# Attention scores times decay on VectorE: two operations over two PSUM banks each, in place of four over one

## The chip, the cores and the metric

The kernel runs on one core of one Trainium2 chip. The metric is the device time of one execution in microseconds (us), lower is better. A core has TensorE (matmul, PE in the rows), VectorE (DVE), ScalarE (ACT), GpSimd (POOL), SyncE (SP) and 16 DMA engines. Each engine works through its own list of instructions in order, and the lists are tied by semaphores.

## The reference

One decoder layer over 32 sequences of 128 rows by 128 columns, all in float32. The first part is an attention with 16 heads of width 8, whose scores are multiplied by a decay matrix before the softmax:

```python
scores = jnp.einsum('bhqd,bhkd->bhqk', qh, k_rec) / math.sqrt(d)
decay = jnp.exp(-LAMBDA_DECAY * jnp.abs(t[:, None] - t[None, :]))
scores = scores * decay[None, None, :, :]
attn = jax.nn.softmax(scores, axis=-1)
out = jnp.einsum('bhqk,bhkd->bhqd', attn, v_rec)
```

A layernorm of x plus this follows; then a second attention over the feature axis (a 128 by 128 Gram matrix of each sequence, softmax in blocks of 8), again with a residual and a layernorm; then a mixture of 8 experts, two for each row, with a residual and a last layernorm.

## The kernel before, in words

The sequences (b = 0 to 31) go through a software pipeline written out by hand. One step s of it holds, on each engine, pieces of up to ten different sequences, and the order of the calls in the loop is the order of the instructions on that engine. After the 32 sequences come the experts: 39 tiles of sorted rows with their weights loaded by SyncE, and then the last layernorm. The first expert weights are requested once VectorE has written a small table (`early_experts`, `early_steps`, `early_rows`, in the steps near the end of the pipeline; the last of them writes `srow`).

Of a sequence's first attention:

- `scores` (TensorE, L776) writes the raw scores of 16 heads into four PSUM banks of four heads each: `heads_bank[0]` and `[1]` are the two banks of `ps_s`, `[2]` and `[3]` those of `ps_t`. One semaphore `scored` tells of all four.
- `decayed_scores(b, i)` (VectorE, L1191) multiplies bank i by the decay and writes 128 x 512 numbers into the SBUF tile `sc`. Then `row_max` (L1202) takes the maximum of eight heads at a time. ScalarE (`exp_heads`, L1025, and `exp_half`, L1031) and GpSimd (`shift`, L508) make the exponentials.
- `trans_p(b, i)` (TensorE, L783) transposes them, and writes into bank i. So it must wait until the decayed scores of the next sequence have been read out of that bank (`decayq[i]`). `copy_p` (ScalarE, pT) takes the transposed heads out, and `mix` and `mix_sums` (L793, L802) make the attention output.
- `sums` (L1208, rinv) and `heads` (L1213, attT) on VectorE finish it, `project` on TensorE (L680) follows, `stats1`, `aggr1` and `shift1` (nm, L1228) prepare the first layernorm, and `norm1` on ScalarE (x, L1043) does it.

Of the second attention: `gram_of` (TensorE, L728) makes the Gram matrix, `masked_gram` (VectorE, gm, L1235) masks it, and waits for the router's logits of another sequence too (L738, which waits for ScalarE's copy xfT); `gram_max` (gmax, L1242), `gram_exp` (ScalarE, gex, L1059), `gram_inv` (VectorE, gsum, L1246), `second_weights` (ScalarE, gA, L1036), `second_out` (TensorE, L718), and `second_sum` (L761), whose semaphore `x_out` releases `own_rank` (VectorE, base_row, L1316) and `stats2`. `norm2` (VectorE, xall, L1273) ends the second layernorm of the sequence.

Of the kernel before, what the change touches and what calls it, by code (L numbers as in the profile page):

```python
# [26 lines left out]
ALU = mybir.AluOpType  # L27
# [3 lines left out]
P = 128  # L31
# [5 lines left out]
def decoder_layer(nc, x, ctx_in, W_q, W_k, W_v, W_o, W_down, W_upk, W_upv, xWv, xbv, xWo, xbo,  # L37
                  ln_g, ln_b, router, eg, eb, W1, b1, W2, b2, Wo, bo, out):
    B, S, D = x.shape
# [3 lines left out]
    DL = W_down.shape[1]  # L43
    HALF = H // 2
    E, _, HID = W1.shape
    CH = HID // P

# [32 lines left out]
    with ExitStack() as es:  # L80
        def sb(name, shape, dt=F32):
            return es.enter_context(nc.sbuf_tensor(name, shape, dt))

        def sem(name):
            return es.enter_context(nc.semaphore(name))
# [10 lines left out]
        decay = sb("decay", [P, P])  # L96
# [25 lines left out]
        sc = sb("sc", [P, 4, HALF, S])  # L122
# [31 lines left out]
        ps_s = es.enter_context(nc.psum_tensor("ps_s", [P, 2, 4, S], F32))  # L154
        ps_t = es.enter_context(nc.psum_tensor("ps_t", [P, 2, 512], F32))
        ps_a = es.enter_context(nc.psum_tensor("ps_a", [P, 512], F32))
        ps_m = es.enter_context(nc.psum_tensor("ps_m", [P, 3, 4, P], F32))
        heads_bank = [ps_s[:, 0], ps_s[:, 1]] + [ps_t[:, k, :].rearrange("p (j s) -> p j s", j=4) for k in range(2)]
# [18 lines left out]
        scored = sem("scored"); decayed = sem("decayed"); maxed0 = sem("maxed0"); maxed1 = sem("maxed1")  # L177
        shifted = sem("shifted"); exped0 = sem("exped0"); exped1 = sem("exped1")
        p_trans = [sem(f"p_trans{i}") for i in range(4)]; pT_ready = [sem(f"pT_ready{i}") for i in range(4)]
        mixed = sem("mixed"); decayq = [sem(f"decayed{i}") for i in range(4)]  # L180
        sums_inv = sem("sums_inv"); attT_ready = sem("attT_ready"); projected = sem("projected")
        stat1 = sem("stat1"); mean1 = sem("mean1"); eps1 = sem("eps1"); rstd1 = sem("rstd1"); x1_ready = sem("x1_ready"); x1b_ready = sem("x1b_ready")
        c_trans = sem("c_trans"); cT_ready = sem("cT_ready"); vp_done = sem("vp_done"); vpT_ready = sem("vpT_ready")
# [12 lines left out]
        def before(eng, s, v):  # L196
            if v > 0:
                eng.wait_ge(s, v)
# [4 lines left out]
        def ever(b):  # L203
            return 0 <= b < B

        def upto(eng, s, b):

            before(eng, s, min(b, B - 1) + 1)
# [8 lines left out]
        def spreads(b):  # L217

            return len(range(AT_ONCE + (b - AT_ONCE) % 2, b, 2))
# [66 lines left out]
        with nc.Block() as block:  # L286
# [345 lines left out]
            def _(pe):  # L632
# [132 lines left out]
                def scores(b):  # L765
                    pe.wait_ge(q_ready, b + 1)
                    if b < AT_ONCE:
                        pe.wait_ge(k_made, b + 1)
                    else:
                        pe.wait_ge(k_spread[b % 2], 16 * (spreads(b) + 1))  # L770
                    for i in range(GRP):
                        before(pe, pT_ready[i], b - 1)
                        if b == 1:
                            pe.wait_ge(decayq[i], 1)
                        rows = slice(32 * i, 32 * i + 32)
                        mm = pe.matmul(heads_bank[i], qT[rows, b % 3, :], kbd[rows, b % 3, :, :], start=True, stop=True)  # L776
                    mm.then_inc(scored, 1)

                def trans_p(b, i):
                    pe.wait_ge((exped0, exped1)[i // 2], b + 1)  # L780
                    upto(pe, decayq[i], b + 1)
                    for j in range(4):
                        mm = pe.transpose(heads_bank[i][:, j, :], sc[:, 2 * (b % 2) + i // 2, 4 * (i % 2) + j, :], ident[:, :])  # L783
                    mm.then_inc(p_trans[i], 1)
# [385 lines left out]
            def _(dve):  # L1170
# [13 lines left out]
                dve.wait_ge(su_v, 5)  # L1184
                dve.wait_ge(cst, 10)

                def decayed_scores(b, i):
                    dve.wait_ge(scored, b + 1)
                    before(dve, p_trans[i], b - 1)
                    j = 4 * (i % 2)  # L1190
                    dve.tensor_tensor(sc[:, 2 * (b % 2) + i // 2, j:j + 4, :], heads_bank[i],  # L1191
                                      decay[:, :].unsqueeze(1).to_broadcast([P, 4, S]), ALU.mult).then_inc(decayq[i], 1)

                def row_max(b, half):
                    slot = 2 * (b % 2) + half
                    dve.wait_ge(decayq[2 * half], b + 1)
                    dve.wait_ge(decayq[2 * half + 1], b + 1)
                    if half == 0:
                        before(dve, exped0, b - 1)
                    else:  # L1200
                        before(dve, shifted, b - 1)
                    dve.tensor_reduce(rowmax[:, slot, :], sc[:, slot], AX.X, ALU.max,  # L1202
                                      negate=True).then_inc((maxed0, maxed1)[half], 1)
# [11 lines left out]
                def stats1(b):  # L1215
                    dve.wait_ge(projected, b + 1)
                    before(dve, mean1, b)
                    dve.bn_stats(st1[:, :], m0a).then_inc(stat1, 1)

                def aggr1(b):  # L1220
                    dve.wait_ge(stat1, b + 1)
                    before(dve, nm1_ready, b)
                    dve.bn_aggr(mv1[:, :], st1[:, :]).then_inc(mean1, 1)
# [15 lines left out]
                def gram_max(b):  # L1239
                    dve.wait_ge(gm_ready, b + 1)  # L1240
                    before(dve, gexp, b)
                    dve.tensor_reduce(gmax[:, :], gm[:, :], AX.X, ALU.max, negate=True).then_inc(gmax_ready, 1)  # L1242

                def gram_inv(b):
                    dve.wait_ge(gexp, b + 1)
                    dve.reciprocal(gsum[:, :], gsum[:, :]).then_inc(ginv, 1)  # L1246

                def stats2(b):
                    dve.wait_ge(x_out, b + 1)
                    upto(dve, ranked, b - 3)  # L1250
                    before(dve, mean2, b)
                    dve.bn_stats(st2[:, :], m2a).then_inc(stat2, 1)
# [23 lines left out]
                def stats4(b):  # L1276
                    dve.wait_ge(xf_ready, b + 1)
                    before(dve, mean4, b)
                    dve.bn_stats(st4[:, :], xf[:, b % 2, :]).then_inc(stat4, 1)

                def aggr4(b):
                    dve.wait_ge(stat4, b + 1)
                    before(dve, nm_ready, b)
                    dve.bn_aggr(mv4[:, :], st4[:, :]).then_inc(mean4, 1)
# [12 lines left out]
                def best_index(b):  # L1297
                    dve.wait_ge(top_ready, b + 1)
                    dve.max_index(experts(xhat, b), top[:, b, :], m2c).then_inc(logits_read, 1)

                def one_hot(b):
                    dve.wait_ge(logits_read, b + 1)
                    before(dve, both_ready, b - 1)
                    if b == 0:
                        dve.wait_ge(rcst, 19)
                    dve.tensor_tensor(oh[:, b % 2, :, :], iota_e[:, :].unsqueeze(1).to_broadcast([P, 2, E]),
                                      experts(xhat, b)[:, 0:2].unsqueeze(2).to_broadcast([P, 2, E]),
                                      ALU.is_equal).then_inc(oh_ready, 1)
# [243 lines left out]

                for s in range(first_step, B):
                    if ever(s - 2): gram_max(s - 2)
                    if ever(s + 1): decayed_scores(s + 1, 2)
                    if ever(s - 5): best_index(s - 5)
                    if ever(s - 2): gram_inv(s - 2)
                    if ever(s - 5): one_hot(s - 5)
                    if ever(s + 1): decayed_scores(s + 1, 3)
                    if ever(s - 1): stats1(s - 1)  # L1560
                    if ever(s - 4): stats4(s - 4)
                    if ever(s - 1): aggr1(s - 1)
                    if ever(s + 1): row_max(s + 1, 0)
                    if ever(s - 4): aggr4(s - 4)
                    if ever(s - 6): row_of(s - 6)
                    if s - 5 == EARLY: early_counts()
                    if ever(s - 5): own_rank(s - 5)
                    if ever(s - 2): stats2(s - 2)
                    if ever(s - 2): aggr2(s - 2)
                    if ever(s - 1): shift1(s - 1)  # L1570
                    if ever(s + 1): row_max(s + 1, 1)
                    if ever(s - 2): centred(s - 2)
                    if s == B - 1: take_rows(0)
                    if ever(s): sums(s)
                    if ever(s - 2): norm2(s - 2)
                    if ever(s + 2): decayed_scores(s + 2, 0)
                    if ever(s - 4): shift4(s - 4)
                    if ever(s): heads(s)
                    if s - 5 == EARLY: early_tiles()
                    if s - 6 == EARLY: early_experts(); early_steps()  # L1580
                    if s - 7 == EARLY: early_rows()
                    if ever(s - 1) and s < B - 1: masked_gram(s - 1)
                    if ever(s + 2): decayed_scores(s + 2, 1)
                    if ever(s - 4) and s < B - 1: best(s - 4)
                for i in range(TILES + 2):
                    expert_step(i)
# [49 lines left out]
```

## Time and profile before

| what | us |
|---|---|
| median of 3 runs | 579.54 (577.62 to 580.62) |
| the profiled execution | 580.02 |
| its span in the trace | 578.3 |
| PE busy in the span | 526.7 (91%) |
| DVE busy | 481.8 (83%) |
| ACT busy | 419.0 (72%) |
| POOL busy | 370.2 (64%) |

The page of the profile divides the span into engines, waits and groups of like instructions. Over the first 300 us (the pipeline of sequences) PE, DVE and ACT are all busy nine tenths of the time or more; after that (the experts) they are less so. Busy shares say little here, so the rows below are mainly those of one step of the pipeline.

### The profile page before, as it was taken

The numbers are of one execution on the slowest core, as the hardware profiler recorded it, in microseconds if no ns is written. First come the engines' busy times: TensorE is split into PE (matmuls) and PEld (weight loads), VectorE is DVE, ScalarE is ACT, GpSimd is POOL, SyncE is SP. The second block draws the span as 40 slices with busy tenths as digits, with TensorE's granted clock in tenths as the row PEclk, the third lists the DMA queues.
The fourth block names the chain that finished last, engine by engine and source line by source line (L and its number), as shares of the span: only waits on it lengthen the run. The fifth ranks groups of instructions, "written<-read, shape, count | busy, mean of one in ns | idle before, by whom it ended". The sixth has DMA issues, their size and how long they took to land.

```text
span 578.3 us, 17958 instructions
## 1 busy us (share of the span) xinstructions
PE 526.7 (91%) x5148; PEld 441.3 (76%) x5148; DVE 481.8 (83%) x1548; ACT 419.0 (72%) x1179; POOL 370.2 (64%) x708
## 2 busy tenths in 40 slices
PE   5899999999999999999887988979999999999395
PEld 3677788787787787877676877868998888888295
DVE  2799999999999999999976878899888878878253
ACT  3799999899899899998777644554667666675034
POOL 5345588888988888888786646753445343443254
PEclk9999999999999999999989989999999999999689
DMA  4512223232421312211025545554656666664373
GB/s 114 141 48 68 44 52 91 55 88 60 119 63 58 92 56 86 59 56 58 23 67 150 156 140 158 166 162 154 204 170 204 205 187 192 200 203 152 104 265 92
DMA packets 78933, 68.83 MB, mean 119 GB/s; under 512 B 17092, under 2 KB 60804, under 8 KB 78836
## 3 DMA queue, kind: packets, MB, share of 16 engines
q1 hardware_dynamic: 74180, 58.38, 35.3%
q0 software_dynamic: 4320, 9.15, 4.7%
q8 instruction: 44, 0.72, 0.5%
q14 instruction: 53, 0.43, 0.2%
q10 hardware_dynamic: 336, 0.15, 0.1%
HBM read 52.85 MB, written 14.80 MB: 117 GB/s over the span
## 4 chain that ended last, share of the span: by engine, by line
PE 24%; DVE 10%; issue 6%; ACT 5%; DMA 4%; POOL 1%; SPq 1%; ACTq 0%; POOLq 0%; DVEq 0%
PE ps_m L843 6%; DVE hid L1468 4%; PE ps_s L823 4%; PE ps_s L825 3%; ACT sil L1090 3%; PE ps_t L823 3%; PE ps_t L825 3%; DMA w1t<-in_L_ffn_W_dram 2%; DVE x2c L1460 1%; DMA expert_out<-yt,dest 1%; DVE hid L1472 1%; PE ps_a L857 1%; DMA g<-expert_out 1%; POOL expert_in L555 0%; PE ps_m L944 0%
## 5 line engine op out<-in xcount | busy, mean ns | idle before, releaser
L843 PEld LDWEIGHTS ps_m<-wot,hid 128*128 128x128 f32 x568 | 84.4, 193 | 19.8 <-DVE hid L1472 8.1
L584 POOL DMA_INDIRECT expert_out<-yt,dest x71 | 71.0, 1000 | 43.0 <-issue 22.7
L843 PE MATMUL ps_m<-wot,hid 128*128 128x128 f32 x568 | 91.7, 281 | 6.3 <-DVE yt L1479 3.4
L1025 ACT ACTIVATE sc<-sc,rowmax 128x128 f32<-128x128 f32 x256 | 77.9, 390 | 0.2 <-DVE rowmax L1202 0.2
L1202 DVE TENSOR_REDUCE rowmax<-sc 128x8 f32<-128x1024 f32 x64 | 76.9, 1204 | 0.3 <-issue 0.3
L555 POOL DMA_INDIRECT expert_in<-xhat,pos x64 | 65.5, 1023 | 16.0 <-issue 14.8
L1083 ACT ACTIVATE x2c<-ps_s,prt 128x256 f32<-128x256 f32 (+1 forms) x78 | 35.5, 455 | 53.3 <-PE ps_s L825 52.2
L508 POOL TENSOR_TENSOR sc<-sc,rowmax 128x1024 f32<-128x1024 f32 x32 | 60.7, 1897 | 8.4 <-DVE rowmax L1202 8.3
L1083 ACT ACTIVATE x2c<-ps_t,prt 128x256 f32<-128x256 f32 (+1 forms) x78 | 35.3, 453 | 33.5 <-PE ps_t L825 32.1
L823 PE MATMUL ps_s<-xg,w2t 128*128 128x256 f32 (+1 forms) x156 | 47.2, 385 | 7.8 <-DVE hid L1468 6.2
L574 POOL COPY bot<-bo_rows 128x128 f32 x39 | 11.8, 303 | 60.4 <-DVE yt L1479 60.4
L823 PE MATMUL ps_t<-xg,w2t 128*128 128x256 f32 (+1 forms) x156 | 45.5, 374 | 4.8 <-DVE hid L1468 4.8
L1191 DVE TENSOR_TENSOR sc<-ps_s,decay 128x512 f32<-128x512 f32 x64 | 43.4, 680 | 5.1 <-PE ps_t L776 4.8
L1090 ACT ACTIVATE sil<-x2c 128x512 f32<-128x512 f32 (+1 forms) x78 | 45.6, 584 | 1.2 <-DVE x2c L1460 1.1
L1468 DVE SCALAR_TENSOR_TENSOR hid<-ps_t,prt,sil 128x256 f32<-128x256 f32 (+1 forms) x78 | 32.3, 455 | 16.2 <-ACT sil L1090 15.6
L825 PE MATMUL ps_s<-xg,w1t 128*128 128x256 f32 (+1 forms) x156 | 43.9, 364 | 0.0
L825 PE MATMUL ps_t<-xg,w1t 128*128 128x256 f32 (+1 forms) x156 | 43.9, 364 | 0.0
L1468 DVE SCALAR_TENSOR_TENSOR hid<-ps_s,prt,sil 128x256 f32<-128x256 f32 (+1 forms) x78 | 32.3, 455 | 13.9 <-ACT sil L1090 13.1
L1191 DVE TENSOR_TENSOR sc<-ps_t,decay 128x512 f32<-128x512 f32 x64 | 43.4, 682 | 0.0
L783 PE MATMUL ps_s<-ident,sc 128*128 128x128 f32 x256 | 39.6, 280 | 1.1 <-DVE sc L1191 1.0
L783 PE MATMUL ps_t<-ident,sc 128*128 128x128 f32 x256 | 38.9, 277 | 0.0
L949 ACT ACTIVATE pT<-ps_s 128x512 f32<-128x512 f32 x64 | 37.6, 587 | 0.8 <-PE ps_s L783 0.8
(283 smaller groups left out, 1569.7 us busy)
## 6 DMA issues: line engine op xcount, KB each, us to landing
w2t<-in_L_ffn_W_dram SPq DMA_DIRECT2D x39, 256.0 KB
w1t<-in_L_ffn_W_dram SPq DMA_DIRECT2D x39, 256.0 KB
wot<-in_L_ffn_Wo_dram SPq DMA_DIRECT2D x39, 256.0 KB
kbd<-key_image SPq DMA_DIRECT2D x29, 256.0 KB
xst<-expert_in SPq DMA_DIRECT2D x32, 137.0 KB, 2.2
g<-expert_out SPq DMA_DIRECT2D x7, 512.0 KB, 8.9
call<-in_ctx_dram SPq DMA_DIRECT2D x8, 256.0 KB, 6.5
out_dram<-xall SPq DMA_DIRECT2D x16, 128.0 KB, 1.9
```

The lines of the kernel that those rows point to most:

```text
L555: pool.indirect_dma_start(xs_dram[:, :], bass.IndirectOffsetOnAxis(ap=pos[:, b, k:k + 1], axis=0), xhat[:, b, :], None).then_inc(scattered ...
L584: pool.indirect_dma_start(ys_dram[:, :], bass.IndirectOffsetOnAxis(ap=dest[:, n, a:a + 1], axis=0), yt[:, par, a, :], None).then_inc(y_out ...
L783: mm = pe.transpose(heads_bank[i][:, j, :], sc[:, 2 * (b % 2) + i // 2, 4 * (i % 2) + j, :], ident[:, :])
L823: pe.matmul(ps_x2[c][:, 0:w], w2t[:, par, P * c:P * c + P], xg[:, par, 0:w], start=True, stop=True)
L825: pe.matmul(ps_x1[c][:, 0:w], w1t[:, par, P * c:P * c + P], xg[:, par, 0:w], start=True, stop=True).then_inc(up, 1)
L843: mm = pe.matmul(ps_y(i)[:, a * P:(a + 1) * P], hid[:, par, c, a * P:(a + 1) * P], wot[:, par, c, :], start=(c == 0 and a == 0), stop=(c = ...
L1025: done = act.activation(sc[:, slot, h, :], sc[:, slot, h, :], ACT.Exp, bias=rowmax[:, slot, h:h + 1])
L1083: act.activation(x2c[:, c, 0:w], ps_x2[c][:, 0:w], ACT.Identity, bias=prt[:, i % 3, 2 + CH + c:3 + CH + c]).then_inc(biased, 1)
L1090: act.activation(sil[:, 2 * h:2 * h + 2, 0:w], x2c[:, 2 * h:2 * h + 2, 0:w], ACT.Silu).then_inc(silued, 1)
L1191: dve.tensor_tensor(sc[:, 2 * (b % 2) + i // 2, j:j + 4, :], heads_bank[i], decay[:, :].unsqueeze(1).to_broadcast([P, 4, S]), ALU.mult).th ...
L1202: dve.tensor_reduce(rowmax[:, slot, :], sc[:, slot], AX.X, ALU.max, negate=True).then_inc((maxed0, maxed1)[half], 1)
L1468: dve.scalar_tensor_tensor(out=hid[:, par, c, 0:w], in0=ps_x1[c][:, 0:w], scalar=prt[:, i % 3, 2 + c:3 + c], in1=sil[:, c, 0:w], op0=ALU.a ...
```

## The change

`decayed_scores(b, half)` now takes two neighbouring banks at once, as one operation with 128 x 1024 numbers in and out, so that there are two of them for a sequence in place of four. The semaphore that tells TensorE that a bank was read is one for each half. In the order of VectorE's list the operation of banks 0 and 1 stands where that of bank 0 stood, and the one of banks 2 and 3 where that of bank 2 stood; the places of banks 1 and 3 are gone.

```diff
-                def decayed_scores(b, i):
+                def decayed_scores(b, half):
+
                     dve.wait_ge(scored, b + 1)
-                    before(dve, p_trans[i], b - 1)
-                    j = 4 * (i % 2)
-                    dve.tensor_tensor(sc[:, 2 * (b % 2) + i // 2, j:j + 4, :], heads_bank[i],
-                                      decay[:, :].unsqueeze(1).to_broadcast([P, 4, S]), ALU.mult).then_inc(decayq[i], 1)
+                    before(dve, p_trans[2 * half], b - 1)
+                    before(dve, p_trans[2 * half + 1], b - 1)
+                    two = ps_s[:, :, :, :].rearrange("p k j s -> p (k j) s") if half == 0 else \
+                        ps_t[:, :, :].rearrange("p k (j s) -> p (k j) s", s=S)
+                    dve.tensor_tensor(sc[:, 2 * (b % 2) + half], two,
+                                      decay[:, :].unsqueeze(1).to_broadcast([P, HALF, S]), ALU.mult).then_inc(decayq[half], 1)
```

```diff
                 def trans_p(b, i):
                     pe.wait_ge((exped0, exped1)[i // 2], b + 1)
-                    upto(pe, decayq[i], b + 1)
+                    upto(pe, decayq[i // 2], b + 1)
```

```diff
                 for s in range(first_step, B):
                     if ever(s - 2): gram_max(s - 2)
-                    if ever(s + 1): decayed_scores(s + 1, 2)
+                    if ever(s + 1): decayed_scores(s + 1, 1)
                     if ever(s - 5): best_index(s - 5)
                     if ever(s - 2): gram_inv(s - 2)
                     if ever(s - 5): one_hot(s - 5)
-                    if ever(s + 1): decayed_scores(s + 1, 3)
...
                     if ever(s - 1) and s < B - 1: masked_gram(s - 1)
-                    if ever(s + 2): decayed_scores(s + 2, 1)
                     if ever(s - 4) and s < B - 1: best(s - 4)
```

VectorE's list in a full step of the pipeline, from `norm2` (xall) on, before:

```order
L1273 TENSOR_SCALAR xall<-ps_m,mv,rs 128x128
L1191 TENSOR_TENSOR sc<-ps_s,decay 128x512
L1289 SCALAR_TENSOR_TENSOR nm<-mv,rs 128x1
L1213 TENSOR_TENSOR attT<-ps_a,rinv 128x128
L1235 SCALAR_TENSOR_TENSOR gm<-ps_m,blkneg 128x128
L1191 TENSOR_TENSOR sc<-ps_s,decay 128x512
L1295 MAX top<-ps_m 128x8
L1242 TENSOR_REDUCE gmax<-gm 128x1
L1191 TENSOR_TENSOR sc<-ps_t,decay 128x512
L1299 MAX_INDEX xhat<-top,ps_m 128x8
L1246 RECIPROCAL gsum<-gsum 128x1
L1306 TENSOR_TENSOR oh<-iota_e,xhat 128x16
```

The same stretch of VectorE's list with the change:

```order
L1275 TENSOR_SCALAR xall<-ps_m,mv,rs 128x128
L1194 TENSOR_TENSOR sc<-ps_s,decay 128x1024
L1291 SCALAR_TENSOR_TENSOR nm<-mv,rs 128x1
L1215 TENSOR_TENSOR attT<-ps_a,rinv 128x128
L1237 SCALAR_TENSOR_TENSOR gm<-ps_m,blkneg 128x128
L1297 MAX top<-ps_m 128x8
L1244 TENSOR_REDUCE gmax<-gm 128x1
L1194 TENSOR_TENSOR sc<-ps_t,decay 128x1024
L1301 MAX_INDEX xhat<-top,ps_m 128x8
L1248 RECIPROCAL gsum<-gsum 128x1
L1308 TENSOR_TENSOR oh<-iota_e,xhat 128x16
```

Bank 1's work has moved from behind gm to before nm, attT and gm; bank 3's work, which stood behind oh, has moved to before gsum. The other place where it matters is the step in which VectorE also plans the first experts (`early_experts` and `early_steps`, begun to cnt); before:

```order
L1191 TENSOR_TENSOR sc<-ps_s,decay 128x512
L1289 SCALAR_TENSOR_TENSOR nm<-mv,rs 128x1
L1213 TENSOR_TENSOR attT<-ps_a,rinv 128x128
L1349 TENSOR_TENSOR begun<-base,tile_no 128x15x8
L1351 TENSOR_REDUCE ecol<-begun 128x15
L1352 TENSOR_SCALAR ecol<-ecol 128x15
L1353 CAST texp<-ecol 1x15
L1357 TENSOR_SCALAR lowest<-base 128x8
L1358 SCALAR_TENSOR_TENSOR lowest<-iota_e,lowest 128x8
L1360 TENSOR_TENSOR cnt<-lowest 128x7
L1361 COPY cnt<-lowest 128x1
L1235 SCALAR_TENSOR_TENSOR gm<-ps_m,blkneg 128x128
```

Here too the operation at the head of the stretch becomes one of 128 x 1024, and the one that followed gm is no longer there. The lists of TensorE, ScalarE, GpSimd and SyncE are the same before and after.

## Rows read from the trace of the kernel before

**Rows 1.** The page, costliest groups: count, busy us, mean ns, idle before.

```profile
L1191 DVE TENSOR_TENSOR sc<-ps_s,decay 128x512 f32<-128x512 f32 x64 | 43.4, 680 | 5.1 <-PE ps_t L776 4.8
```

**Rows 2.** Timeline of VectorE over one full step: start us, duration us.

```profile
211.61 0.31 DVE L1273 TENSOR_SCALAR xall<-ps_m,mv,rs 128x128 f32<-128x128 f32 x1
211.84 0.68 DVE L1191 TENSOR_TENSOR sc<-ps_s,decay 128x512 f32<-128x512 f32 x1
212.44 0.20 DVE L1289 SCALAR_TENSOR_TENSOR nm<-mv,rs 128x1 f32<-128x1 f32 x1
212.56 0.28 DVE L1213 TENSOR_TENSOR attT<-ps_a,rinv 128x128 f32<-128x128 f32 x1
213.02 0.29 DVE L1235 SCALAR_TENSOR_TENSOR gm<-ps_m,blkneg 128x128 f32<-128x128 f32 x1 [0.19 <-issue]
213.23 0.68 DVE L1191 TENSOR_TENSOR sc<-ps_s,decay 128x512 f32<-128x512 f32 x1
...
213.91 0.27 DVE L1242 TENSOR_REDUCE gmax<-gm 128x1 f32<-128x128 f32 x1
214.10 0.68 DVE L1191 TENSOR_TENSOR sc<-ps_t,decay 128x512 f32<-128x512 f32 x1
...
214.84 0.14 DVE L1246 RECIPROCAL gsum<-gsum 128x1 f32<-128x1 f32 x1
...
216.13 1.19 DVE L1202 TENSOR_REDUCE rowmax<-sc 128x8 f32<-128x1024 f32 x1
217.24 0.17 DVE L1284 BATCH_NORM_AGGREGATE mv<-st 128x2 f32<-128x6 f32 x1
...
217.43 0.15 DVE L1316 TENSOR_TENSOR base_row<-ps_m,own 1x8 f32<-1x8 f32 x1
...
218.03 0.14 DVE L1228 SCALAR_TENSOR_TENSOR nm<-mv,rs 128x1 f32<-128x1 f32 x1
...
220.41 0.31 DVE L1273 TENSOR_SCALAR xall<-ps_m,mv,rs 128x128 f32<-128x128 f32 x1
```

**Rows 3.** Waits of VectorE from 60 to 260 us: us in total, times, longest.

```profile
DVE gm L1235 <- issue: 5.0, 21, 0.7
DVE base_row L1316 <- issue: 0.4, 1, 0.4
```

**Rows 4.** Timeline of ScalarE in the same step.

```profile
212.16 0.27 ACT L949 ACTIVATE xfT<-ps_m 128x128 f32<-128x128 f32 x1
...
214.03 0.28 ACT L949 ACTIVATE qT<-ps_m 128x128 f32<-128x128 f32 x1
214.21 0.40 ACT L1059 ACTIVATE gex<-gm,gmax 128x128 f32<-128x128 f32 x1
...
215.09 0.39 ACT L1036 ACTIVATE gA<-gex,gsum 128x128 f32<-128x128 f32 x1
...
218.26 0.46 ACT L1043 ACTIVATE x<-ps_m,nm,rs 128x128 f32<-128x128 f32 x1 [0.60 <-issue]
```

**Rows 5.** Timeline of TensorE in the same step (PEld is the load of weights).

```profile
212.57 0.36 PE L738 MATMUL ps_m<-router_w,xfT 128*128 128x8 f32 x2
...
215.70 0.30 PEld L718 LDWEIGHTS ps_m<-vpT,gA 128*128 128x128 f32 x2
...
216.95 0.39 PE L761 MATMUL ps_m<-x1b,ident 128*128 128x128 f32 x2
```

**Rows 6.** Timeline of VectorE in a step five steps later.

```profile
256.09 0.31 DVE L1273 TENSOR_SCALAR xall<-ps_m,mv,rs 128x128 f32<-128x128 f32 x1
...
256.91 0.15 DVE L1289 SCALAR_TENSOR_TENSOR nm<-mv,rs 128x1 f32<-128x1 f32 x1
256.98 0.28 DVE L1213 TENSOR_TENSOR attT<-ps_a,rinv 128x128 f32<-128x128 f32 x1
```

**Rows 7.** Timeline of ScalarE in the step behind the planning.

```profile
288.39 0.40 ACT L1059 ACTIVATE gex<-gm,gmax 128x128 f32<-128x128 f32 x1 [2.00 <-DVE gmax L1242]
```

**Rows 8.** The chain that ended last: start us, us, what.

```profile
296.59 0.21 DVE srow L1369
...
300.72 3.23 DMA w1t<-in_L_ffn_W_dram
```

More of the change, by code:

```diff
@@ L179, in decoder_layer @@
         p_trans = [sem(f"p_trans{i}") for i in range(4)]; pT_ready = [sem(f"pT_ready{i}") for i in range(4)]
-        mixed = sem("mixed"); decayq = [sem(f"decayed{i}") for i in range(4)]
+        mixed = sem("mixed"); decayq = [sem(f"decayed{half}") for half in range(2)]
         sums_inv = sem("sums_inv"); attT_ready = sem("attT_ready"); projected = sem("projected")
@@ L773, in scores @@
                         if b == 1:
-                            pe.wait_ge(decayq[i], 1)
+                            pe.wait_ge(decayq[i // 2], 1)
                         rows = slice(32 * i, 32 * i + 32)
@@ L1185, in _ @@
                 dve.wait_ge(cst, 10)
-                def decayed_scores(b, i):
+                def decayed_scores(b, half):
                     dve.wait_ge(scored, b + 1)
-                    before(dve, p_trans[i], b - 1)
-                    j = 4 * (i % 2)
-                    dve.tensor_tensor(sc[:, 2 * (b % 2) + i // 2, j:j + 4, :], heads_bank[i],
-                                      decay[:, :].unsqueeze(1).to_broadcast([P, 4, S]), ALU.mult).then_inc(decayq[i], 1)
+                    before(dve, p_trans[2 * half], b - 1)
[4 more added lines that the diff above has]
+                                      decay[:, :].unsqueeze(1).to_broadcast([P, HALF, S]), ALU.mult).then_inc(decayq[half], 1)
                 def row_max(b, half):
                     slot = 2 * (b % 2) + half
-                    dve.wait_ge(decayq[2 * half], b + 1)
-                    dve.wait_ge(decayq[2 * half + 1], b + 1)
+                    dve.wait_ge(decayq[half], b + 1)
                     if half == 0:
```

## The prediction

> **What bounds the kernel now.** I read the page first: the changed operation costs 680 ns for 512 columns, 64 times for each of two tiles [rows 1], 86.8 us of VectorE in all, all of it in the pipeline of sequences. The waits come next. Between 60 and 260 us VectorE hardly waits at all: 5.0 us for gm in 21 waits, one wait of 0.4 at base_row [rows 3]. From these two views alone VectorE is the bound, and anything taken from it is time. The timeline of one step says something finer, and the forecast rests on that.
>
> A full step lasts 8.80 us, from xall at 211.61 to xall at 220.41 [rows 2]. Follow in it who is released by whom:
>
> - VectorE's gm starts 0.09 after the end of TensorE's L738 (212.57 + 0.36 = 212.93, gm at 213.02) [rows 2, 5], and has 0.19 of idle time ahead of it. L738 starts 0.14 after ScalarE's xfT ends (212.16 + 0.27 = 212.43) [rows 4, 5]. So the idle time is ScalarE's doing.
> - gmax ends at 214.18, gex starts at 214.21: released by VectorE. But qT starts 0.18 before gex [rows 2, 4], and such a copy occupies ScalarE for about 0.16 (it lasts 0.28, and rows of ScalarE overlap by some 0.1). So gex can come forward by 0.02 at most.
> - gA starts 0.88 behind gex, by ScalarE's own work between them; TensorE's load for L718 starts 0.61 behind gA (0.22 behind its end) [rows 4, 5].
> - L761 ends at 217.34, 1.64 behind the start of that load, and base_row starts 0.09 later [rows 2, 5]. It is TensorE that releases VectorE here. From base_row VectorE runs without a gap to nm (0.60) and on to the next xall (2.98 in all), and nm's end at 218.17 releases ScalarE's x at 218.26, after ScalarE was idle for 0.60 [rows 2, 4].
>
> So a step is a ring through three engines: xall, gm, gmax (VectorE), gex, gA (ScalarE), L718 to L761 (TensorE), base_row to xall (VectorE). Of VectorE's list only two stretches lie on this ring: xall to gmax, and base_row to xall. What stands between gmax and base_row is beside it, unless it makes gsum late, because gA waits for gsum too. gsum ends at 214.98 and gA starts at 215.09 [rows 2, 4]: a slack of 0.11, less a latency of about 0.03 as from gmax to gex.
>
> **What the change does to the step.** First the price of the new operation, which the trace of before doesn't have. The 512 column one stands 0.60 from start to start (211.84 to 212.44), of a duration of 0.68. The 128 column attT lasts 0.28, so a column costs (0.68 - 0.28) / 384 = 1.04 ns, and 512 more cost 0.53: duration 1.21, start to start 1.13. The bounds: the 128 x 1024 rowmax, read from SBUF, stands 1.11 from the next row [rows 2]; and if nothing is saved by joining, 2 x 0.60 = 1.20. I take 1.13, since it comes from the same operation on PSUM. VectorE's work falls by 2 x 0.07 = 0.14 for each sequence, 32 x 0.14 = 4.5 us in all.
>
> Now the order. The joined operation of banks 0 and 1 starts at 211.84. Then nm comes at 212.97, attT 0.12 later as in this step, or 0.07 later as in the step at 256.91 [rows 6]; gm 0.20 behind attT (0.28 less the overlap of 0.08), at 213.24 to 213.29. That is 0.22 to 0.27 later than before, and L738 has long been there, so the idle 0.19 ahead of gm is filled. gmax used to stand 0.89 behind gm with bank 1's 0.60 between them, and now stands 0.29 behind: 213.53 to 213.58, some 0.35 earlier. This frees gex, but only by the 0.02 that qT allows. The second joined operation starts 0.19 behind gmax. gsum stood 0.74 behind the start of bank 2's operation (214.10 to 214.84), and now stands 0.74 - 0.60 + 1.13 = 1.27 behind it. So gsum starts at 214.99 to 215.04, ends 0.14 later, and gA can start 0.03 behind that, at 215.16 to 215.21, against 215.09. The load for L718, L761, base_row and everything up to the next xall move with it. **A step becomes 0.07 to 0.12 longer, I take 0.10.** The work taken away from bank 3's old place is beside the ring: VectorE arrives at base_row about 0.35 to 0.4 earlier (0.60 less the 0.15 to 0.20 by which gsum is late) and waits there for L761. TensorE's other waits keep their cover. The transposes of bank 0 need the joined operation's end, 213.05, and came only after L738 and three further products; those of bank 2 need 213.77 + 1.21 = 214.98, and stand directly before L718's load at 215.70.
>
> The count: 27 steps have gA and a normal planning load, 27 x 0.10 = 2.7 us. Two steps have the planning work between attT and gm. There ScalarE's gex is idle for up to 2.00 us before it and is released by gmax [rows 7]. Before, gA stood 0.30 + 0.88 = 1.18 behind the start of gmax; now it stands 0.19 + 1.27 + 0.14 + 0.03 = 1.63 behind it, and gmax comes 0.07 earlier: 0.38 later for each of the two, 0.8 us. Against it: not all steps take 8.80. From 211.61 to 256.09 five steps take 8.90 each [rows 2, 6], so that the five hold 0.5 us of stalls. A stall of VectorE at base_row such as the one of 0.4 [rows 3] disappears in the new slack. I give 0.5 back for these. The first expert's weights are loaded after srow, which VectorE writes at the end of this stretch, and the chain runs through that load [rows 8], so nothing later catches the delay up. **Sum: 2.7 + 0.8 - 0.5 = +3.0 us.** The profiled execution would be 580.02 + 3.0 = 583.0, 0.5 above the median of the runs shown; on the median 579.54 it is 582.5. I forecast 582.4.
>
> The Trainium skill speaks against this sign. "VectorE: DVE Perf Modes", section on the TRN2 errata, says that a large tile pays the fixed cost once and many small ones pay it each time, and recommends tiles of 512 elements or more. "Vector Engine (DVE) Microarchitecture Reference", section on measured stream behaviour, puts that cost at about 75 ns an instruction after overlap; the trace's 0.60 for 512 columns of 1.04 ns leaves 0.07, so they agree. By these pages alone the estimate would be 64 x 75 ns = 4.8 us faster. They price an instruction, not the place at which it stands.
>
> **The rivals.**
>
> - *Faster, VectorE sets the pace.* If what ends last at each step were VectorE's own list, the saved 0.14 would count in full, 32 x 0.14 = 4.5 us: 575.0. If the idle time ahead of gm (5.0 us in 21 waits) came back as well, 570. For it speak VectorE's almost gapless list and the pages above. Against it: base_row is released by L761, and gex could start only 0.02 earlier. It decides if gsum's row comes out 0.07 or more earlier than I have it and TensorE and ScalarE have slack that I don't see. Chance 0.13.
> - *No change.* The latency from gsum to gA or the fixed parts are a little smaller, and stalls of the other engines cover the 0.10, as VectorE now has slack behind oh. -1 to +1 us: 579.5. Chance 0.22.
> - *A dearer operation.* If crossing into a second bank costs as much as a second instruction, start to start is 1.20. Both operations are ahead of gsum, so a step is 0.14 longer still: 29 x 0.14 = 4.1 us more, 586.5. Nothing in the trace reads two banks in one row, so it is open. Chance 0.12.
> - *Forecast.* gsum is late by what I worked out, +1.5 to +5 us: 581 to 584.5. Chance 0.53, about half of it on either side of +2.9 us.
>
> **How the numbers follow.** A measurement of this kernel can tell about 0.5%, 2.9 us, from no change. Slower by more: the dearer operation 0.12 and about half of the forecast, 0.28, together 0.40. Within: the other half, 0.25, no change 0.22, 0.47. Faster: 0.13. The range 577 to 587 takes in no change and the dearer operation, and leaves out the rival with the full gain (0.10 of it) and a tail above.
>
> **What would show it.** In the trace after, the L1194 rows should last 1.21, and stand 1.13 from the next. gm should have no idle time ahead of it. gmax should come about 1.95 behind xall in place of 2.30, while gex stays 2.6 behind xall, now released by qT. gA should start 0.03 behind gsum's end, and a normal step should take 8.87 to 8.92. The waits should show a new one of about 0.4 at base_row in nearly every step, put down to TensorE's L761 or L752. If instead a step takes 8.65 to 8.75, the ring isn't what I read, and VectorE was the bound; if a step takes 9.0 or more, the price of the operation is wrong. The forecast would also be wrong if the planning steps, where gmax releases gex, shortened rather than lengthened.

## The result and the profile after

The changed kernel took **583.03 us**, the median of 5 runs (581.79 to 583.18), against 579.54 us for the kernel before in 5 runs beside it (577.62 to 580.62): a ratio of 1.006, 95% interval 1.0037 to 1.0082. It is slower by 0.6%, just above what can be told from no change. Run once more (e7 below), it gave 1.0061 (1.0039 to 1.0084). The profiled execution of after took 581.79 us, with a span of 580.1; that of before took 580.02. This pair happens to lie only 1.8 apart, while the medians lie 3.5 apart.

The page of after gives the price of the operation that the trace before could not show. Columns: count, busy us, mean ns, idle before.

```profile
L1194 DVE TENSOR_TENSOR sc<-ps_s,decay 128x1024 f32<-128x1024 f32 x32 | 38.8, 1214 | 4.5 <-PE ps_t L776 4.3
L1194 DVE TENSOR_TENSOR sc<-ps_t,decay 128x1024 f32<-128x1024 f32 x32 | 38.8, 1214 | 0.0
```

A joined operation lasts 1214 ns, two of before 2 x 680 [rows 1]. VectorE has been relieved as intended: 77.6 us in place of 86.8 by durations, and by starts, which is what counts, 1.13 each in place of 1.20. Reading over two PSUM banks costs nothing extra: the 512 further columns take 534 ns, 1.04 ns each, as between 128 and 512 columns before.

The timeline of VectorE over one step of after (start us, duration us), to be laid beside [rows 2]:

```profile
213.26 0.31 DVE L1275 TENSOR_SCALAR xall<-ps_m,mv,rs 128x128 f32<-128x128 f32 x1
213.49 1.21 DVE L1194 TENSOR_TENSOR sc<-ps_s,decay 128x1024 f32<-128x1024 f32 x1
214.62 0.15 DVE L1291 SCALAR_TENSOR_TENSOR nm<-mv,rs 128x1 f32<-128x1 f32 x1
214.69 0.28 DVE L1215 TENSOR_TENSOR attT<-ps_a,rinv 128x128 f32<-128x128 f32 x1
214.89 0.28 DVE L1237 SCALAR_TENSOR_TENSOR gm<-ps_m,blkneg 128x128 f32<-128x128 f32 x1
...
215.20 0.29 DVE L1244 TENSOR_REDUCE gmax<-gm 128x1 f32<-128x128 f32 x1
215.40 1.22 DVE L1194 TENSOR_TENSOR sc<-ps_t,decay 128x1024 f32<-128x1024 f32 x1
...
216.68 0.14 DVE L1248 RECIPROCAL gsum<-gsum 128x1 f32<-128x1 f32 x1
...
219.22 0.15 DVE L1318 TENSOR_TENSOR base_row<-ps_m,own 1x8 f32<-1x8 f32 x1 [0.30 <-issue]
...
222.16 0.31 DVE L1275 TENSOR_SCALAR xall<-ps_m,mv,rs 128x128 f32<-128x128 f32 x1
```

ScalarE in the same step, beside [rows 4]:

```profile
215.76 0.28 ACT L949 ACTIVATE qT<-ps_m 128x128 f32<-128x128 f32 x1
215.92 0.41 ACT L1059 ACTIVATE gex<-gm,gmax 128x128 f32<-128x128 f32 x1
...
216.86 0.40 ACT L1036 ACTIVATE gA<-gex,gsum 128x128 f32<-128x128 f32 x1
```

And the waits of VectorE from 60 to 260 us (us in total, times, longest), beside [rows 3]:

```profile
DVE base_row L1318 <- issue: 11.3, 22, 0.6
```

Read them by what stands behind xall. gm has come from +1.41 to +1.63, without idle time ahead of it. gmax has gone forward from +2.30 to +1.94, but gex stands 0.16 behind qT, as close as ScalarE's own work lets it, at +2.66 against +2.60. gsum has gone back from +3.23 to +3.42, and gA, 0.04 behind gsum's end, from +3.48 to +3.60. The step takes 8.90 instead of 8.80. The slack that VectorE won all lies ahead of base_row: 11.3 us of waiting in 22 steps where there was one wait of 0.4. A wait is 0.51 on average: about 0.14 of work saved, the 0.24 that used to stand ahead of gm, and the 0.10 by which the step is longer. The engine has less to do and waits more, and the kernel is slower.

### The profile page after: what moved, and what is told of

It reads as the page before. It is cut to its first block, busy times and chain, and to the rows that moved or that the text cites. A ratio compares the mean times of both kernels' runs of the same rounds, so it can differ in the third digit from the quotient of the medians.

```text
span 580.1 us, 17830 instructions
## 1 busy us (share of the span) xinstructions
PE 527.3 (91%) x5148; PEld 440.3 (76%) x5148; DVE 475.9 (82%) x1484; ACT 421.3 (73%) x1179; POOL 369.9 (64%) x708
## 4 chain that ended last, share of the span: by engine, by line
PE 56%; ACT 14%; DVE 13%; issue 11%; DMA 4%; SPq 1%; POOL 0%; ACTq 0%; DVEq 0%; POOLq 0%
ACT sc L1025 6%; PE ps_m L843 6%; PE ps_t L783 5%; PE ps_s L823 5%; PE ps_s L783 5%; DVE hid L1470 4%; PE ps_s L825 4%; ACT sil L1090 3%; PE ps_t L823 3%; PE ps_t L825 3%; PE ps_m L698 2%; DMA w1t<-in_L_ffn_W_dram 2%; PE ps_m L718 2%; PE ps_m L680 2%; PE ps_a L793 2%
## 5 line engine op out<-in xcount | busy, mean ns | idle before, releaser
L508 POOL TENSOR_TENSOR sc<-sc,rowmax 128x1024 f32<-128x1024 f32 x32 | 60.7, 1897 | 7.7 <-DVE rowmax L1204 7.6
L823 PE MATMUL ps_s<-xg,w2t 128*128 128x256 f32 (+1 forms) x156 | 48.2, 392 | 7.7 <-DVE hid L1470 6.6
L823 PE MATMUL ps_t<-xg,w2t 128*128 128x256 f32 (+1 forms) x156 | 45.5, 374 | 3.5 <-DVE hid L1470 3.4
L1470 DVE SCALAR_TENSOR_TENSOR hid<-ps_s,prt,sil 128x256 f32<-128x256 f32 (+1 forms) x78 | 32.3, 455 | 13.6 <-ACT sil L1090 13.1
L1194 DVE TENSOR_TENSOR sc<-ps_s,decay 128x1024 f32<-128x1024 f32 x32 | 38.8, 1214 | 4.5 <-PE ps_t L776 4.3
L783 PE MATMUL ps_t<-ident,sc 128*128 128x128 f32 x256 | 39.0, 277 | 2.3 <-DVE sc L1194 2.3
L783 PE MATMUL ps_s<-ident,sc 128*128 128x128 f32 x256 | 39.0, 277 | 0.1
L1194 DVE TENSOR_TENSOR sc<-ps_t,decay 128x1024 f32<-128x1024 f32 x32 | 38.8, 1214 | 0.0
```

The source lines that it names most:

```text
L823: pe.matmul(ps_x2[c][:, 0:w], w2t[:, par, P * c:P * c + P], xg[:, par, 0:w], start=True, stop=True)
L1194: dve.tensor_tensor(sc[:, 2 * (b % 2) + half], two, decay[:, :].unsqueeze(1).to_broadcast([P, HALF, S]), ALU.mult).then_inc(decayq[half], 1)
L1470: dve.scalar_tensor_tensor(out=hid[:, par, c, 0:w], in0=ps_x1[c][:, 0:w], scalar=prt[:, i % 3, 2 + c:3 + c], in1=sil[:, c, 0:w], op0=ALU.a ...
```

## The experiments

Each was timed in 5 rounds against the kernel before on the same chip. My theory: the time goes by when gsum, and with it gA, comes out in each step. The rivals were a dear operation over two banks and a bound by VectorE's own list, and later GpSimd.

**One half joined at a time.** Banks 0 and 1 only, and banks 2 and 3 only.

```diff
# e1_half0_joined, against before
-                    if ever(s + 2): decayed_scores(s + 2, 0)
+                    if ever(s + 2): decayed_two(s + 2, 0)
...
-                    if ever(s + 2): decayed_scores(s + 2, 1)
# e2_half1_joined, against before
-                    if ever(s + 1): decayed_scores(s + 1, 2)
+                    if ever(s + 1): decayed_two(s + 1, 1)
...
-                    if ever(s + 1): decayed_scores(s + 1, 3)
```

> Only banks 0 and 1 are joined, at bank 0's old place; banks 2 and 3 keep their own operations at their old places. Ring theory (gsum's place on VectorE sets when gA starts, and with it the step): gm comes 0.22 later, gmax 0.35 earlier, bank 2's operation is only 0.60 long again, so gsum starts 3.1 behind xall, held by gex and no longer by VectorE, and gA starts 3.46 to 3.48 behind xall, released by ScalarE. A step is 8.78 to 8.80, as before; the planning steps gain 0.07 each. 578.5 to 579.5 us. Rival A (the joined operation itself or its two-bank wait costs the time): half of the loss stays, 581.3. Rival B (VectorE's total work sets the pace): half of its saving shows, 577.

> Only banks 2 and 3 are joined, at bank 2's old place; banks 0 and 1 keep their own operations at their old places. Ring theory: gmax stays at 2.30 behind xall, the joined operation starts at 2.49, gsum at 3.77, gA at 3.95 against 3.48 before, so a step is 0.47 longer, 9.27; over 29 steps +13.6, 593 us, more than three times the loss of the whole change. Rival A: half of the loss, 581.3. Rival B: 577.

Measured: the first 576.60 us against 578.99, ratio 0.9954 (0.9933 to 0.9975). **It beats both kernels.** The second 590.64, ratio 1.0199 (1.0164 to 1.0234). The timeline of VectorE and ScalarE in one step of the first:

```profile
201.56 0.31 DVE L1282 TENSOR_SCALAR xall<-ps_m,mv,rs 128x128 f32<-128x128 f32 x1
...
203.50 0.28 DVE L1251 TENSOR_REDUCE gmax<-gm 128x1 f32<-128x128 f32 x1
203.70 0.68 DVE L1200 TENSOR_TENSOR sc<-ps_t,decay 128x512 f32<-128x512 f32 x1
...
204.66 0.16 DVE L1255 RECIPROCAL gsum<-gsum 128x1 f32<-128x1 f32 x1
...
204.11 0.42 ACT L1059 ACTIVATE gex<-gm,gmax 128x128 f32<-128x128 f32 x1
...
204.97 0.43 ACT L1036 ACTIVATE gA<-gex,gsum 128x128 f32<-128x128 f32 x1
```

and in one step of the second:

```profile
210.50 0.32 DVE L1282 TENSOR_SCALAR xall<-ps_m,mv,rs 128x128 f32<-128x128 f32 x1
...
212.83 0.27 DVE L1251 TENSOR_REDUCE gmax<-gm 128x1 f32<-128x128 f32 x1
...
214.29 0.14 DVE L1255 RECIPROCAL gsum<-gsum 128x1 f32<-128x1 f32 x1
...
214.47 0.40 ACT L1036 ACTIVATE gA<-gex,gsum 128x128 f32<-128x128 f32 x1 [0.34 <-DVE gsum L1255]
```

In the first, gsum stands at +3.10 and gA at +3.41, behind gex alone; in the second they stand at +3.79 and +3.97, and ScalarE visibly waits for gsum. Undisturbed steps take 8.78 and 9.27 (the two shown, with a short stall further on, 8.86 and 9.35): gA is 0.07 earlier and 0.49 later than before, steps 0.02 shorter and 0.47 longer. Both kernels hold 32 joined operations and give VectorE the same relief, but lie 14 us apart, so the place of the joined operation and not its price decides. The rivals of a dear operation and of a bound by VectorE's list fall here. The second was 11.7 us slower against 13.6 expected. The first was about 2 us better than expected: over the 19 steps from xall 95.65 to 263.64 its mean is 8.84, against 8.91 before (95.91 to 265.15), a difference larger than the 0.02 of an undisturbed step. It has fewer stalls. I took this for VectorE's new slack, which keeps stalls elsewhere from delaying the step. That is not shown: the change has more slack, and its mean of 9.00 is 0.10 above its undisturbed step, as the 8.91 before is 0.11 above 8.80.

**The order without the joining.** The kernel before, with each pair of operations side by side where the joined one would stand.

```diff
# e4_order_only, against before
                     if ever(s + 1): decayed_scores(s + 1, 2)
+                    if ever(s + 1): decayed_scores(s + 1, 3)
...
-                    if ever(s + 1): decayed_scores(s + 1, 3)
...
                     if ever(s + 2): decayed_scores(s + 2, 0)
+                    if ever(s + 2): decayed_scores(s + 2, 1)
...
-                    if ever(s + 2): decayed_scores(s + 2, 1)
```

> Four operations over one bank each as before, but standing at the two places of the change: banks 0 and 1 where bank 0 stood, banks 2 and 3 where bank 2 stood. Ring theory: everything ahead of gsum is 0.14 longer than in the changed kernel, gA at 3.71 behind xall, a step 9.02 to 9.04; 586 to 587 us. So the order alone costs 7 us and the joining gives 4 of them back. Rival A (the joined operation is what costs): at most the time before, 579.5. Rival B (VectorE's work sets the pace): 579.5.

Measured: 585.57, ratio 1.0104 (1.0071 to 1.0137). Its timeline of VectorE shows a pair as one row of two:

```profile
227.73 1.28 DVE L1191 TENSOR_TENSOR sc<-ps_t,decay 128x512 f32<-128x512 f32 x2
229.08 0.14 DVE L1246 RECIPROCAL gsum<-gsum 128x1 f32<-128x1 f32 x1
```

From the start of the pair to gsum it is 1.35, where the joined operation has 1.28: joining is worth 0.07 on each. **So the change is two things: an order that costs 6.6 us (585.57 - 578.99), and a joining that gives back some 3 of them** (the change was timed beside other runs of the kernel before; by the undisturbed steps, 9.06 against 8.90, it would be 0.16 a step). The two pages of the Trainium skill quoted in the prediction price the second alone. With its sign they are right, and the 0.07 for each instruction is what the 75 ns of "Vector Engine (DVE) Microarchitecture Reference", section on measured stream behaviour, says. The advice of "VectorE: DVE Perf Modes", section on the TRN2 errata, is given for operations that read SBUF, and here the scores come from PSUM and only the decay from SBUF.

**gsum ahead of best_index.** In the changed kernel, gsum is put directly behind the joined operation.

```diff
# e3_gsum_first, against after
                     if ever(s + 1): decayed_scores(s + 1, 1)
-                    if ever(s - 5): best_index(s - 5)
                     if ever(s - 2): gram_inv(s - 2)
+                    if ever(s - 5): best_index(s - 5)
```

> The changed kernel with gsum put ahead of the router's index search on VectorE, so that only the joined operation stands between gmax and gsum. The index search occupied 0.15. Ring theory: gsum starts 3.27 behind xall in place of 3.42, gA can start at 3.45 and is then held by ScalarE's own row at 3.46; a step is 8.76 to 8.80 in place of 8.90. 579 to 580 us: the whole loss goes, with nothing else changed. Rival A: 583 as the changed kernel. Rival B: 583, since VectorE's work is the same.

Measured: 581.49, ratio 1.0053 (1.003 to 1.0076), less of a gain than my theory has it. gsum did come 0.15 earlier, but gA by 0.09 in the step shown below and by 0.04 in the median step from 60 to 260 us (+3.56 against +3.60), and at the last xall ahead of the planning steps e3 had won 0.9 of the 2.3 us (275.81; the change 276.72, before 274.46). GpSimd, ScalarE and VectorE in one step of it:

```profile
149.93 0.32 DVE L1275 TENSOR_SCALAR xall<-ps_m,mv,rs 128x128 f32<-128x128 f32 x1
...
153.21 0.15 DVE L1248 RECIPROCAL gsum<-gsum 128x1 f32<-128x1 f32 x1
153.54 0.17 DVE L1308 TENSOR_TENSOR oh<-iota_e,xhat 128x16 f32<-128x16 f32 x1
...
149.12 1.90 POOL L508 TENSOR_TENSOR sc<-sc,rowmax 128x1024 f32<-128x1024 f32 x1
...
153.80 0.20 POOL L534 TENSOR_TENSOR both<-oh 128x8 f32<-128x8 f32 x1 [0.26 <-DVE oh L1308]
...
151.05 1.06 ACT L1031 ACTIVATE sc<-sc 128x1024 f32<-128x1024 f32 x1
152.57 0.41 ACT L1059 ACTIVATE gex<-gm,gmax 128x128 f32<-128x128 f32 x1
...
153.44 0.42 ACT L1036 ACTIVATE gA<-gex,gsum 128x128 f32<-128x128 f32 x1
```

gA is now held by gex (153.44 - 152.57 = 0.87, ScalarE's own work), and gex came late because ScalarE's exponential of the scores (L1031) waited for GpSimd's shift (L508, end 151.02). GpSimd itself waits 0.26 for oh, which VectorE makes late. There is a second ring, through GpSimd, that the reading before the change had not found: oh, both (L534), GpSimd's work up to the shift of the scores, ScalarE's exponential, gex. In the kernel before its lateness was hidden; gsum's lateness hid it in the change.

That ring isn't the whole of it. Behind the planning steps e3 was 2.4 us ahead of the change (xall 296.55 against 298.96). Its first expert product came no earlier. TensorE in the change, and in e3:

```profile
307.12 0.67 PE L823 MATMUL ps_s<-xg,w2t 128*128 128x256 f32 x2 [0.21 <-DMA w1t<-in_L_ffn_W_dram]
```

```profile
307.07 0.70 PE L823 MATMUL ps_s<-xg,w2t 128*128 128x256 f32 x2 [1.67 <-DMA w1t<-in_L_ffn_W_dram]
```

SyncE requested w1t 1.81 behind w2t in e3 (304.09 and 302.28), and 0.43 behind it in the change (304.14 and 303.71). Why isn't settled. So in the profiled execution the start of the experts took back what e3 had won.

**Both rings opened, and one alone.** GpSimd takes both (`choices`) later, so that it needn't wait for oh.

```diff
# e5_gsum_first_choices_later, against e3; e6_choices_later_alone, against after
-                    if ever(s - 5) and s < B: choices(s - 5)
                     if ever(s - 2): biased_sum(s - 2)
+                    if ever(s - 5) and s < B: choices(s - 5)
```

> The changed kernel with gsum ahead of the index search, and on GpSimd the counting of choices (L534, which waits for VectorE's oh) behind the biased sum (L517) in place of ahead of it. Second-ring theory (what was left of the loss in the run before is GpSimd: oh is late, L534 waits for it, shift and exp_half move with it, and so qT, gex and gA): L534's wait of 0.26 goes, exp_half falls back from 1.12 to 1.04 behind xall, gex to 2.56, gA to 3.43 to 3.46; a step 8.78 to 8.80 and 577.5 to 579 us. Rival (the rest of the loss is elsewhere, in the joined operation or in the planning steps): 581.5 as without the move.

> The changed kernel with only the move on GpSimd (the counting of choices behind the biased sum); gsum stays where the change has it. Ring theory: gsum at 3.43 behind xall still holds gA at 3.60, so a step stays at 8.90 and the time at that of the changed kernel, 582 to 583 us, though L534's wait is gone. Rival (GpSimd's wait alone makes the loss): 578 to 579 us.

> The changed kernel once more, on the chip of these runs, for comparison: 582 to 583 us by every theory.

Measured: e5 580.59, ratio 1.0026 (1.0008 to 1.0045); e6 582.63, ratio 1.0065 (1.004 to 1.0091); the change again 582.68. GpSimd's wait alone, then, is worth nothing while gsum holds gA. With both opened, GpSimd and ScalarE in one step of e5 (its xall at 202.49) are

```profile
206.65 0.20 POOL L534 TENSOR_TENSOR both<-oh 128x8 f32<-128x8 f32 x1
...
205.07 0.42 ACT L1059 ACTIVATE gex<-gm,gmax 128x128 f32<-128x128 f32 x1
...
205.96 0.41 ACT L1036 ACTIVATE gA<-gex,gsum 128x128 f32<-128x128 f32 x1
```

with no wait at L534 and gA back at +3.47, as before. At the last xall ahead of the planning steps e5 stood at 274.63, the kernel before at 274.46 and the change at 276.72: the loss of the normal steps was gone. Yet the total was 2 us above its kernel before, and my expectation for it was missed. What was left had to lie behind 274 us.

**The planning steps.** There, in the change, the timeline of TensorE (the last item: what it waited for) reads

```profile
292.15 0.63 PE L783 MATMUL ps_t<-ident,sc 128*128 128x128 f32 x4 [1.51 <-DVE sc L1194]
...
294.73 1.94 PE L793 MATMUL ps_a<-pT,vpad 128*32 128x128 f32 x32
296.43 1.57 PE L802 MATMUL ps_a<-pT,pick 128*32 128x128 f32 x32
```

with VectorE behind it at

```profile
286.73 0.31 DVE L1275 TENSOR_SCALAR xall<-ps_m,mv,rs 128x128 f32<-128x128 f32 x1
...
292.07 0.14 DVE L1248 RECIPROCAL gsum<-gsum 128x1 f32<-128x1 f32 x1
...
298.08 0.96 DVE L1210 RECIPROCAL rinv<-ps_a 128x128 f32<-128x128 f32 x1 [1.03 <-PE ps_a L802]
298.96 0.31 DVE L1275 TENSOR_SCALAR xall<-ps_m,mv,rs 128x128 f32<-128x128 f32 x1
```

The same work of TensorE in the kernel before:

```profile
288.24 0.63 PE L783 MATMUL ps_s<-ident,sc 128*128 128x128 f32 x4 [1.03 <-DVE sc L1191]
...
291.44 1.08 PE L793 MATMUL ps_a<-pT,vpad 128*32 128x128 f32 x32
292.34 1.06 PE L802 MATMUL ps_a<-pT,pick 128*32 128x128 f32 x32
```

The windows of 2 us show TensorE's granted clock (busy us and instructions of PE, PEld, DVE, ACT and POOL, then the clock, DMA share, GB/s). After:

```profile
290.00:292.00 2.00, 0.65 (x6) 0.45 (x4) 1.81 (x7) 0.98 (x3) 0.33 (x1) 1.00 0.12 39
292.00:294.00 2.00, 1.73 (x13) 1.55 (x14) 2.00 (x11) 1.75 (x5) 1.47 (x6) 1.00 0.00 0
294.00:296.00 2.00, 2.00 (x28) 1.69 (x31) 1.18 (x8) 1.11 (x4) 1.84 (x6) 0.52 0.01 4
296.00:298.00 2.00, 2.00 (x49) 1.68 (x38) 1.05 (x2) 2.00 (x8) 1.83 (x3) 0.63 0.00 0
```

From 290 to 292 TensorE worked 0.65 of 2 us, waiting for the joined operation. From 294 to 298 the granted clock was 0.52 and 0.63, most of the time at the lower level of 1.2 GHz, and the two products of L793 and L802 took 3.27 from start to end (294.73 to 298.00) in place of 1.96 (291.44 to 293.40): 1.31 us, and VectorE waited for them. The Trainium skill, "TensorE: Matmul & The Clock Gate", Part 1, says that a block sets the array's clock by how busy the array has been recently, down to 1.2 GHz; the trace agrees as far as the order of events goes, and e3 below shows a like wait with no fall.

The size is seen by laying the kernels side by side, two planning steps together, xall to xall. Before 20.12 (274.46 to 294.58), after 22.24 (276.72 to 298.96), the change again 22.23, e6 22.49, e5 22.44, but e3 **20.74** (275.81 to 296.55). e3 has a wait of 1.45 at L783 as well, but its clock stayed at 1.00 there, and its L793 and L802 took 1.08 and 1.06. So without the fall the two steps cost 0.6 more than before (0.9 with e3's gain of 0.15 in each given back), and with it 2.1. Of the change's 2.1 the first step has 0.37 (9.64 before, 10.01 after) and the second 1.75 (10.48 and 12.23).

**The step behind them takes half of it back.** It takes 10.30 before and 9.19 in the change, 1.11 less. VectorE and GpSimd in the kernel before, right behind xall at 294.58:

```profile
294.81 0.79 DVE L1289 SCALAR_TENSOR_TENSOR nm<-mv,rs 128x1 f32<-128x1 f32 x1
```

```profile
293.69 1.90 POOL L508 TENSOR_TENSOR sc<-sc,rowmax 128x1024 f32<-128x1024 f32 x1
```

This nm ends with GpSimd's shift (295.60 and 295.59). In e3 the same nm lasts 1.00 and ends at 297.78, the shift at 297.77. In the change it comes after the shift, at 299.19, and lasts 0.15. That is 0.64 of the 1.11. The rest lies where TensorE's clock was at 1.2 GHz in the kernel before, from 297 to 300 (four products of L783 take 1.06 there and 0.60 in the change). Over all three steps the change costs 1.0 more than before (31.42 against 30.42). e3, with the full clock throughout and gsum 0.15 earlier in each of two steps, costs 0.6 (30.99). The slow products, then, cost next to nothing by the end of the third step.

Then I tried to take VectorE's planning work out of its place between attT and gm, to behind oh and one step later.

```diff
# e8_plan_moved, against after; e9_plan_moved_all, against e5
+                    if s - 6 == EARLY: early_tiles()
+                    if s - 7 == EARLY: early_experts(); early_steps()
                     if ever(s - 1): stats1(s - 1)
...
-                    if s - 5 == EARLY: early_tiles()
-                    if s - 6 == EARLY: early_experts(); early_steps()
```

> The changed kernel with the planning of the experts (early_tiles, early_experts, early_steps) moved from ahead of gm to behind one_hot of the next step, where VectorE waits 0.65 for L761 anyway. Theory: the planning delayed gm, gmax, the joined operation of banks 2 and 3 and with it the transposes of bank 2, for which TensorE stood idle 1.5 us; now it costs only what exceeds the wait, 1.29 - 0.65 and 1.85 - 0.65, 1.8 us in place of the 4.4 us that the two steps now exceed two of 8.90, and TensorE's clock has no idle time to fall after. 2.6 us less than the changed kernel: 580.0. Normal steps stay at 8.90. Rival (the planning steps lose no more than the 0.8 us of the prediction): at most 0.8 less, 582.

> The same move of the planning in the kernel with gsum ahead of the index search and the counting of choices behind the biased sum. Steps of 8.8 to 8.9 as there, and 2.6 us less than its 580.6: 578, as fast as before the change or a little faster. This would account for the whole loss: gsum's place, GpSimd's wait for oh, and the planning steps. Rival (something else of the joined operation remains): 580 or more.

Measured: e8 581.96, ratio 1.0053 (1.0037 to 1.0069), 0.7 less than the change beside it by the medians and 0.5 by the ratios, within the noise, where 2.6 was expected: a miss. Its two steps took 20.90, but the fall of the clock moved behind them, and the third step took 10.71 in place of 9.19, so that the first expert product came at 307.14 (307.12 in the change). Windows of e8 and e9:

```profile
296.00:302.00 6.00, 4.46 (x21) 4.09 (x21) 5.32 (x23) 5.33 (x17) 4.97 (x8) 0.58 0.13 30
```

```profile
296.00:302.00 6.00, 5.57 (x25) 5.42 (x26) 4.06 (x22) 4.70 (x13) 4.97 (x10) 0.50 0.20 51
```

e9, with all three moves, took 578.13 against 578.78, ratio 0.9982 (0.9969 to 0.9994): as expected, the whole loss is gone although its clock is low there too, and the change's joined operations are all in. It is still no better than joining half 0 alone.

## Why the prediction was right, point by point

The delay of the change grows along the profiled pair like this (us):

| where | before | after | later by |
|---|---|---|---|
| xall, a first full step | 95.91 | 96.36 | 0.45 |
| last xall of a normal step | 265.15 | 267.39 | 2.24 |
| xall ahead of the planning steps | 274.46 | 276.72 | 2.26 |
| xall behind them | 294.58 | 298.96 | 4.38 |
| srow | 296.59 | 300.25 | 3.66 |
| first expert product (L823) | 303.99 | 307.12 | 3.13 |
| first yt, the result of an expert tile | 319.5 | 323.3 | 3.8 |
| last yt | 539.2 | 542.2 | 3.0 |
| end of the span | 578.3 | 580.1 | 1.8 |

- **The ring.** It is what the prediction said, shown by e1 against e2: equal work, 14 us apart. A step follows gA's row within 0.05 in all four orders (gA +0.12, -0.07, +0.49 and, in e4, +0.25; step +0.10, -0.02, +0.47, +0.26).
- **The price of the operation.** Forecast 1.21 long and 1.13 from start to start; measured 1.214 and 1.13. The dearer rival is out.
- **gm, gmax, gex.** Forecast 0.22 to 0.27 later, 0.35 earlier, no earlier than qT allows; measured 0.22, 0.36, and 0.06 later. That gex can't use an early gmax held. The sign doesn't hang on it alone, though: gex and ScalarE's own work would allow gA at +3.54, and gsum held it to +3.60.
- **gsum and gA.** Forecast 0.15 to 0.20 and 0.07 to 0.12 later; measured 0.19 and 0.12. The step was forecast at 8.87 to 8.92, and took 8.90.
- **The wait at base_row.** Forecast 0.4 in nearly every step, put down to L761 or L752; measured 11.3 / 22 = 0.51, in 22 steps. VectorE arrives 0.60 - 0.19 = 0.41 earlier, and L761, which the forecast left where it was, comes 0.12 later. The view puts it down to "issue", so I had its name wrong.
- **The normal steps.** Forecast +2.7, less 0.5. Measured 2.24 at xall 267.39. The sum of 2.2 fits, its parts less well. The 19 steps from xall 96 on brought 1.79, or 0.094 each, so that stalls gave back about 0.1 there and not 0.5. And 0.45 was there at xall 96 already, 0.33 of it at the very first xall (43.18 and 43.51).
- **The planning steps: right by luck.** "I give ... 0.8 us" was the lateness of gsum alone, 0.38 for each, and gA did come 0.47 and 0.37 later. The first of the two steps is longer by 0.37 as forecast, the second by 1.75. The prediction hadn't priced the 1.31 us of products at 1.2 GHz, which stand in both executions of the change that were profiled. TensorE's wait of 1.51 for bank 2's scores alone was no extra cost: e3 has it too (1.45).
- **"Nothing later catches the delay up" was wrong.** The third step gave back 0.64 at nm, and more where the clock was low in the kernel before (its window from 296 to 302 shows 0.72) and not after 298 in the change. From xall 276.72 to the first expert product the delay grew by 3.13 - 2.26 = 0.87. The 0.8 holds there because a loss and a return, neither of them in the sum, nearly cancel.
- **The sum.** +3.0 forecast, +3.5 measured by the medians, and 3.1 at the first expert in the profiled pair. Behind it the delay goes to 3.8 and back to 3.0, and the spans end 1.8 apart; the second profile of the change ends 4.1 behind the kernel before. In the tail from 536 to 560 the granted clock is 0.72 before, 0.79 after and 0.72 in the second profile. So the ends scatter by 2 us from execution to execution, and the agreement of the sum to 0.5 is partly luck.
- **The Trainium skill's rules on instruction size**, as the prediction quotes them, would have given 4.8 us faster. Joining is worth about 3 (e4 against the change), and is lost to the order that comes with it.
- **Not foreseen:** the ring through GpSimd. It changed nothing in the change itself (e6), and limits what a repair of gsum gives (e3).

Open: why the clock fell at 294 in some kernels and not in e3, with nearly the same wait, isn't settled. Nor is why e1 has fewer stalls and gains some 2 us more than its gA row accounts for. In its profile, the fastest of its executions, the clock doesn't fall between 290 and 350 at all, where in the kernel before it falls twice (the window from 330 to 340 shows 0.83 there and 1.00 in e1).

## What to carry to other kernels

On an engine that works in order, joining two operations also moves the second to the place of the first. Before that, find which operations of the engine's list others wait for, and join only where none of them comes later than it is needed: with banks 0 and 1 alone gmax came 0.36 earlier and gsum wasn't held up, and the kernel gained 0.46%; with banks 2 and 3 alone gsum came 0.56 later, and it lost 2%. Less busy time with a new wait of the same engine (here 11.3 us at base_row) means that the engine wasn't the bound. Price the odd steps apart from the normal ones, with the waits of TensorE in them, since it may run at half its clock behind one, and follow the delay on past them: a later instruction that waits anyway can take part of it back.

## What the hardware showed

- One VectorE instruction over two neighbouring PSUM banks runs as fast as over one: 1214 ns for 1024 columns, 680 ns for 512, so 1.04 ns for each further column.
- The granted clock of TensorE fell after a short wait: 0.65 us of work between 290 and 292, full clock until 294, then 0.52. 32 products of L793 went from 1.08 to 1.94 us. In e3, with a like wait and 0.76 us of work between 290 and 292, it stayed full.
- One small VectorE instruction is held by GpSimd's shift of 128 x 1024 numbers: where nm (128 x 1, 0.15 us by itself) starts while the shift runs, it ends 0.01 to 0.02 behind it. It lasts 0.79 at 294.81 in the kernel before, 1.00 at 296.78 in e3, and 0.20 in the step of [rows 2] (its end at 212.64, the shift's at 212.62). The 128 x 512 operation at 211.84, which reads PSUM, runs beside the same shift at its usual 0.68. With the change nm comes behind the shift.
